# Rotary self-attention of the second layer rebuilt in transposed layout, with its own normalisation

## What was changed

The separate normalisation block before the rotary attention goes, and `rope_attention` does the normalisation itself: the statistics and the rows as before, and the turning of each group of four tiles between its matmuls. Queries and keys are projected with channels on partitions, for 512 rows at once, and each twice: once with the weights and once with a copy of them whose two halves are exchanged. The rotation is then, for queries and for keys, two `scalar_tensor_tensor` from PSUM on VectorE (add the bias, multiply by cosine or signed sine) and a sum. The softmax scale is folded into the query's angles. Value and output weights are multiplied into one matrix once per launch, and the value bias goes through the output weights into the bias that is added to X. The probabilities stay unnormalised, are turned by VectorE and weigh the values in 32x128 tiles, one for each sequence. ScalarE divides by the sums; GpSimd adds the result to X for the first three blocks, VectorE does both for the last. Most buffers come in pairs. In the diff, lines of the kernel above that are taken out are not shown again, but for one.

```diff
--- before.py
+++ after.py
@@ -1393,233 +1393,259 @@
     sem = lambda n: cx.enter_context(nc.semaphore(f"{name}_{n}"))
...
+    names = ("merged", "wvo_ready", "bias_ready", "xb_ready", "xnt_ready", "qk_mm", "turned", "q_roped", "k_roped",
+             "v_mm", "v_ready", "scored", "max_ready", "exp_done", "rsum_ready", "p_turned", "o_mm", "o_scaled",
+             "x_updated")
     s = {n: sem(n) for n in names}
     TB = 4
     NBLK = T // TB
...
+    WB = TB * P
+    stage = norms.stages
+    norms.stages += 1
     with ExitStack() as mem:
         sb = lambda n, sh, d=F32: mem.enter_context(nc.sbuf_tensor(f"{name}_{n}", sh, d))
         ps = lambda n, sh: mem.enter_context(nc.psum_tensor(f"{name}_{n}", sh, F32))
...
+        wqk, wvt, wo, bqk, bv, bo = (W[n] for n in ("wqk", "wvt", "wo", "bqk", "bv", "bo"))
...
+        parts = [[sb(f"part{m}{n}", [P, WB]) for n in range(2)] for m in range(2)]
+        roped = [[sb(f"roped{m}{n}", [P, WB]) for n in range(2)] for m in range(2)]
+        v = [sb(f"v{n}", [P, TB, D]) for n in range(2)]
+        nmax, sums, rsum = ([sb(f"{k}{n}", [P, TB]) for n in range(2)] for k in ("nmax", "sums", "rsum"))
+        pr, prT = ([sb(f"{k}{n}", [P, TB, S]) for n in range(2)] for k in ("pr", "prT"))
+        o_rows = sb("o_rows", [P, TB, D])
+        xt_ps = ps("xt_ps", [P, WB])
+        qk_ps = [ps(f"qk_ps{m}", [P, WB]) for m in range(4)]
+        v_ps, sc_ps, o_ps = ps("v_ps", [P, TB, D]), ps("sc_ps", [P, 512]), ps("o_ps", [P, TB, P])
         block = mem.enter_context(nc.Block())
+        quads = [slice(S * b, S * b + S) for b in range(BT)]
+        group = lambda i: slice(i * WB, (i + 1) * WB)
+        angles = lambda n, m: con[n][:, m * S:(m + 1) * S].unsqueeze(1).broadcast_to([P, WB // S, S])
         @block.tensor
         def _(pe):
             W["wait"](pe)
...
+            def merge_weights():
+                nc.tensor.matmul(o_ps[:, 0, :], wvt[:, :], wo[:, :], start=True, stop=True)
+                nc.tensor.matmul(o_ps[:, 1, :], bv[:, 0:1].broadcast_to([P, P]), wo[:, :], start=True,
+                                 stop=True).then_inc(s["merged"], 1)
+            def turn_rows(i):
+                pe.wait_ge(norms.xn_dve, stage * NBLK + i + 1)
+                pe.wait_ge(norms.xn_act, stage * NBLK + i + 1)
+                wait(pe, s["xnt_ready"], i)
+                for t in range(TB):
+                    last = nc.tensor.transpose(xt_ps[:, t * P:(t + 1) * P], XN[:, TB * i + t, :], con["ident"])
+                last.then_inc(norms.xt_ready, 1)
+            def project(i, m):
+                if m == 0:
+                    pe.wait_ge(s["xnt_ready"], i + 1)
+                wait(pe, s["turned"], 4 * (i - 1) + m + 1)
+                nc.tensor.matmul(qk_ps[m][:, :], wqk[:, m, :], XNT[:, group(i)], start=True,
+                                 stop=True).then_inc(s["qk_mm"], 1)
+            def values(i):
+                if i == 0:
+                    pe.wait_ge(s["wvo_ready"], 1)
                 wait(pe, s["v_ready"], i)
...
+                for t in range(TB * i, TB * i + TB):
+                    last = nc.tensor.matmul(v_ps[:, t % TB, :], XNT[:, t * P:(t + 1) * P], wvo[:, :], start=True,
+                                            stop=True)
+                last.then_inc(s["v_mm"], 1)
             def score(i):
...
+                pe.wait_ge(s["q_roped"], i + 1)
+                pe.wait_ge(s["k_roped"], i + 1)
                 wait(pe, s["exp_done"], TB * i)
                 for t in range(TB):
...
+                    for b, r in enumerate(quads):
+                        c = slice(P * t + S * b, P * t + S * b + S)
+                        last = nc.tensor.matmul(sc_ps[r, S * t:S * t + S], roped[0][i % 2][:, c], roped[1][i % 2][:, c],
                                                 start=True, stop=True)
                 last.then_inc(s["scored"], 1)
             def weigh(i):
...
+                pe.wait_ge(s["p_turned"], i + 1)
                 pe.wait_ge(s["v_ready"], i + 1)
...
+                if i == 0:
+                    pe.wait_ge(s["wvo_ready"], 1)
+                    pe.wait_ge(s["bias_ready"], 1)
+                wait(pe, s["o_scaled"], i)
                 for t in range(TB):
...
+                    for r in quads:
+                        last = nc.tensor.matmul(o_ps[r, t, :], prT[i % 2][r, t, :], v[i % 2][r, t, :], start=True,
+                                                stop=True)
                 last.then_inc(s["o_mm"], 1)
...
+            merge_weights()
+            turn_rows(0)
             for i in range(NBLK):
...
+                project(i, 0)
+                project(i, 1)
+                if i:
+                    score(i - 1)
+                project(i, 2)
+                project(i, 3)
+                values(i)
                 if i + 1 < NBLK:
...
+                    turn_rows(i + 1)
+                if i:
+                    weigh(i - 1)
+            score(NBLK - 1)
+            weigh(NBLK - 1)
         @block.scalar
         def _(act):
+            W["wait"](act)
             def place(i):
...
+                act.wait_ge(norms.xt_ready, stage * NBLK + i + 1)
+                nc.scalar.copy(XNT[:, group(i)], xt_ps[:, :]).then_inc(s["xnt_ready"], 1)
+            def values(i):
+                act.wait_ge(s["v_mm"], i + 1)
+                wait(act, s["o_mm"], i - 1)
+                nc.scalar.copy(v[i % 2][:, :, :], v_ps[:, :, :]).then_inc(s["v_ready"], 1)
             def exponentials(i):
...
+                act.wait_ge(s["max_ready"], i + 1)
+                wait(act, s["p_turned"], i - 1)
+                wait(act, s["rsum_ready"], i - 1)
                 for t in range(TB):
...
+                    nc.scalar.activation(pr[i % 2][:, t, :], sc_ps[:, S * t:S * t + S], ACT.Exp,
+                                         bias=nmax[i % 2][:, t:t + 1],
+                                         accum_out=sums[i % 2][:, t:t + 1]).then_inc(s["exp_done"], 1)
+            def scaled(i):
                 act.wait_ge(s["o_mm"], i + 1)
...
+                act.wait_ge(s["rsum_ready"], i + 1)
+                wait(act, s["x_updated"], i)
+                for t in range(TB):
+                    last = nc.scalar.activation(o_rows[:, t, :], o_ps[:, t, :], ACT.Identity,
+                                                scale=rsum[i % 2][:, t:t + 1])
+                last.then_inc(s["o_scaled"], 1)
+            nc.scalar.activation(table[:, 0:1], con["positive"], ACT.Sqrt)
+            act.wait_ge(s["merged"], 1)
+            nc.scalar.copy(wvo[:, :], o_ps[:, 0, :]).then_inc(s["wvo_ready"], 1)
+            act.wait_ge(norms.square_ready, stage + 1)
+            nc.scalar.activation(rstd[:, :], rvar[:, :], ACT.Sqrt).then_inc(norms.rstd_ready, 1)
+            act.wait_ge(norms.shift_ready, stage + 1)
+            for t in range(TB - 1, T, TB):
+                nc.scalar.activation(XN[:, t, :], X[:, t, :], ACT.Identity, bias=shift[:, t:t + 1],
+                                     scale=rstd[:, t:t + 1]).then_inc(norms.xn_act, 1)
             place(0)
...
+            nc.scalar.activation(table[:, 1:2], con["positive"], ACT.Exp, scale=-1.0)
             for i in range(NBLK):
+                values(i)
+                if i + 1 < NBLK:
+                    place(i + 1)
+                if i:
+                    scaled(i - 1)
                 exponentials(i)
...
         @block.gpsimd
         def _(pool):
...
+            for i in range(NBLK - 1):
+                pool.wait_ge(s["xb_ready"], 1)
+                pool.wait_ge(s["o_scaled"], i + 1)
+                xb = X[:, i * TB:(i + 1) * TB, :]
+                nc.gpsimd.tensor_tensor(xb, o_rows[:, :, :], xb, ALU.add).then_inc(s["x_updated"], 1)
         @block.vector
         def _(dve):
             W["wait"](dve)
...
+            for t in range(T):
+                last = nc.vector.bn_aggr(mv[:, t, :], norms.stats[:, t, :])
+            chain = Chain(dve, norms.step, norms.steps)
+            chain.then(last)
+            chain.then(nc.vector.tensor_scalar_add(rvar[:, :], mv[:, :, 1], EPS))
+            nc.vector.reciprocal(rvar[:, :], rvar[:, :]).then_inc(norms.square_ready, 1)
+            norms.steps += chain.n
+            dve.wait_ge(norms.rstd_ready, stage + 1)
+            nc.vector.scalar_tensor_tensor(shift[:, :], mv[:, :, 0], -1.0, rstd[:, :], ALU.mult,
+                                           ALU.mult).then_inc(norms.shift_ready, 1)
+            for i in range(NBLK):
+                for t in range(TB * i, TB * i + TB - 1):
+                    last = nc.vector.tensor_scalar(XN[:, t, :], X[:, t, :], mv[:, t, 0:1], rstd[:, t:t + 1],
+                                                   ALU.subtract, ALU.mult)
+                last.then_inc(norms.xn_dve, 1)
+            dve.wait_ge(s["merged"], 1)
+            nc.vector.tensor_tensor(bias[:, :], o_ps[:, 1, :], bo[:, :], ALU.add).then_inc(s["bias_ready"], 1)
+            dve.wait_ge(s["bias_ready"], 1)
```

(115 more changed lines are left out.)

46 lines of the change are left out of this document (2 added, 44 removed).

## The program it belongs to

```python
def _rope(x):                      # x: (64, 32, 128), half = 64
    cos, sin = (jnp.cos(ang), jnp.sin(ang))      # ang: (32, 64)
    x1, x2 = (x[..., :half], x[..., half:])
    return jnp.concatenate([x1 * cos - x2 * sin, x1 * sin + x2 * cos], axis=-1)

def _L1_attn_ref(x, w_qkv, b_qkv, w_o, b_o, ...):
    qkv = x @ w_qkv.T + b_qkv
    Q, K, V = jnp.split(qkv, 3, axis=-1)
    Q, K = (_rope(Q), _rope(K))
    k = min(TOP_K, S)              # 32 of 32: attn_bias is 0 everywhere
    logits = jnp.einsum('bqd,bkd->bqk', Q, K) * scale + attn_bias
    attn = jax.nn.softmax(logits, axis=-1)
    return jnp.einsum('bqk,bkd->bqd', attn, V) @ w_o.T + b_o

x = x + _L1_xattn_ref(_layernorm(x), ctx_512, ...)
x = x + _L1_attn_ref(_layernorm(x), L1_attn_w_qkv, ...)
x = x + _L1_ffn_ref(_layernorm(x), ...)
```

## Where the time went without the edit

| what | value |
|---|---|
| median time, 3 executions | 1136.65 us |
| profiled execution, its own time | 1137.67 us |
| profiled execution, span of the profile | 1135.9 us |
| PE busy | 919.1 us (81%) |
| DVE busy | 787.8 us (69%) |
| ACT busy | 638.2 us (56%) |
| POOL busy | 653.8 us (58%) |
| stretch 897 to 950 us: PE, DVE, ACT, POOL busy | 24.05, 32.40, 11.49, 15.30 of 53 us |
| the same stretch: granted TensorE clock | 0.76 of full speed |

### Its profile

How to read it: one execution, slowest core, us unless ns; L and a number is a source line. 1 busy time by engine, 2 the same in 40 slices (tenths; PEclk the granted TensorE clock), 3 DMA queues, 4 the chain that set the end, 5 groups by cost and what they waited for, 6 DMA issues and landing times. The chain is left out here.

```text
span 1135.9 us, 39968 instructions
## 1 busy us (share of the span) xinstructions
PE 919.1 (81%) x14428; PEld 791.6 (70%) x14429; DVE 787.8 (69%) x1782; ACT 638.2 (56%) x2010; POOL 653.8 (58%) x717
## 2 busy tenths in 40 slices
PE   2799999999689999796993899998999445549983
PEld 1678877788578889654992788787877334439872
DVE  6678788878677777653647688887888664566544
ACT  2788988888534444342422788888888321214330
POOL 4888888888222222134752888888887132027772
PEclk9899999999899999976996899999999776559996
DMA  7111111110400000010125110111110000101124
GB/s 225 35 26 39 37 31 25 37 37 2 168 2 1 0 0 0 1 38 14 49 77 220 44 37 24 37 37 30 26 37 3 2 1 1 37 17 49 51 47 134
DMA packets 24521, 47.67 MB, mean 42 GB/s; under 512 B 4800, under 2 KB 16576, under 8 KB 23808
## 3 DMA queue, kind: packets, MB, share of 16 engines
q1 hardware_dynamic: 20480, 38.56, 11.3%
q0 software_dynamic: 3968, 8.13, 2.6%
HBM read 39.47 MB, written 7.21 MB: 41 GB/s over the span
## 5 line engine op out<-in xcount | busy, mean ns | idle before, releaser
L428 ACT ACTIVATE x_probs<-x_sc,x_nmax 128x257 f32<-128x257 f32 x512 | 236.0, 474 | 66.8 <-DVE x_nmax L495 64.3
L572 PE MATMUL x_sc<-x_kt,x_qbd 128*128 128x257 f32 x1024 | 252.5, 390 | 4.3 <-ACT x_probs L428 2.8
L503 DVE STREAM_TRANSPOSE x_probsT<-x_probs 128x512 f32<-128x512 f32 x256 | 179.5, 701 | 82.5 <-ACT x_probs L428 79.3
L572 PEld LDWEIGHTS x_sc<-x_kt,x_qbd 128*128 128x128 f32 x1024 | 179.2, 191 | 39.0 <-ACT x_probs L428 13.4
L495 DVE TENSOR_REDUCE x_nmax<-x_sc 128x2 f32<-128x514 f32 x256 | 164.8, 673 | 22.9 <-PE x_sc L572 22.2
L307 POOL TENSOR_TENSOR x_qbd<-x_qt,consts 128x512 f32<-128x512 f32 x128 | 136.1, 1063 | 41.5 <-DVE x_qt L449 11.1
L408 ACT COPY cross_vb<-x_vs 32x512 f32<-32x512 f32 x192 | 117.4, 611 | 3.2
L591 PE MATMUL x_oacc<-x_probsT,cross_vb 128*32 128x32 f32 x8192 | 98.0, 199 | 11.2 <-DVE x_probsT L503 10.5
L428 ACT ACTIVATION_READ_ACCUMULATOR x_probs<-x_sc,x_nmax 128x1 f32 x512 | 103.9, 203 | 0.0
L1226 POOL DMA_INDIRECT f_rows<-inbox,source x62 | 63.8, 1030 | 69.4 <-POOLq L962 48.5
L558 PE MATMUL x_pj<-cross_ctx_hl,cross_whi 128*128 128x258 f32 x256 | 81.6, 340 | 25.9 <-POOL cross_ctx_hl L204 23.9
(11 more groups left out here) (227 smaller groups left out, 1847.8 us busy)
## 6 DMA issues: line engine op xcount, KB each, us to landing
cross_ctx_raw<-in_ctx SPq DMA_DIRECT2D x64, 258.0 KB, 3.8
w<-in_f_w SPq DMA_DIRECT2D x1, 3456.0 KB, 12.9
w<-in_f_w SPq DMA_DIRECT2D x1, 3072.0 KB, 10.6
inbox<-rows SPq DMA_DIRECT2D x2, 1024.0 KB, 4.5
rows<-f_outbox SPq DMA_DIRECT2D x8, 256.0 KB, 4.1
w<-in_f_w SPq DMA_DIRECT2D x1, 1728.0 KB, 18.6
w<-in_f_w SPq DMA_DIRECT2D x1, 1536.0 KB, 13.9
x<-in_x SPq DMA_DIRECT2D x2, 512.0 KB, 4.6
```

The lines of the kernel that those rows point to most:

```text
L428: nc.scalar.activation(probs[q][:, j, :], sc[j // 2][:, j % 2, 0:KV], ACT.Exp, bias=nmax[q][:, j:j + 1], accum_out=sums[q][:, j:j + 1]).th ...
L503: nc.vector.transpose(probsT[q][:, 2 * h:2 * h + 2, :], probs[q][:, 2 * h:2 * h + 2, 0:256]).then_inc(s["p_transposed"], 1)
L572: last = nc.tensor.matmul(sc[j // 2][:, j % 2, 0:KV], qbd[p][:, b, G * j:G * (j + 1), :], KT[p][:, b, 0:KV], start=True, stop=True)
```

## Timing with the edit

The kernel now needs 3.2% less time.

The changed kernel takes 1101.24 us (median; 1100.87 to 1102.59) against 1137.43 us beside it. The ratio is 0.9678, with a 95% interval of 0.965 to 0.9706. That is 36.2 us less, inside the predicted range (1089 to 1109 us) and 4 us above the 1097 us forecast.

What follows compares the result with a forecast made beforehand. It took hand-overs between engines, none full, as the bound. First rotation held until 898 us, about 7 us to the second block's queries, three 7.3 us periods and a 3 us drain end at 930: 1136.65 - 40, predicted 1097 us, range 1089 to 1109.

Steps and rivals of the forecast that it cites:

- The stage: Cross-attention's last statistics to the first of the expert stage's input, 889.9 to 970.2 us, some 80 us, no engine full.
- The wait of 8 us: In each 16 us block before the change, TensorE idles 8 us waiting for GpSimd's spread matrix.
- The slow sine products: Two sine products on VectorE at 1.77 us each, stretched beside GpSimd's cosine product; such a pass takes 0.69 us elsewhere.
- The new period: Each block of the changed stage takes 7.3 us, with some 6.5 us of work on TensorE.
- one more projection: The change adds one projection on TensorE; a 512-column product costs about 0.9 us, and four are counted per block.
- The sum: The stage's start, three periods of 7.3 us and a drain end at 930 us, saving 40 us.
- The bias sum: At the stage's start, the bias sum over X, 2.3 us, holds the first rotation until 898 us.
- the second block's queries: After the bias sum, about 7 us pass until the second block's queries.
- the drain: Work at the stage's end, after three periods of 7.3 us: about 3 us.
- stretching its passes: GpSimd's additions can stretch VectorE by 1 to 3 us.
- The way to the other side: TensorE stays at 1.2 GHz, weighings run one by one: 20 us per block, kernel near 1150 us; slower given 0.02.
- the milder form: Slow TensorE clock or serial weighing alone, giving 1105 to 1115 us.

## Afterwards

### Why the prediction was right

**The main cause.** The 38.5 us that the stage lost (80.3 to 41.8 us) came from breaking a ring of waits between VectorE and TensorE, and the largest part of it that was measured was rotating queries and keys in the layout in which they are scored. With the old rotation alone put back into the changed kernel the stage took 61.6 us, 19.8 us more, and the kernel 1118.28 us: half of the stage's gain in the profiled execution, and 17 of the 36.2 us by the medians. There TensorE waited at least 4.3 us in each block for VectorE's rotation, then turned its result and weighed at 1.2 GHz and began the next projection there, and VectorE waited up to 5.5 us for that projection. The changed kernel projects queries and keys twice each, but needs no turning of them, and TensorE is busy in 6.62 of the 7.09 us of a period.

How much of the 19.8 us belongs to the layout alone is not shown. In that experiment TensorE turned before it weighed the block before and projected the next block behind both; an order that projects ahead, as the kernel before did, was not run with it.

**How the parts add up.** One path through the measured kernels is: the stage before, 80.3 us; with merged weights and tiled weighing alone 73.0; with all of the change but the rotation 61.6; with all of it 41.8. The steps are 7.3, 11.4 and 19.8 us. The middle step holds the interleaved order, the pairs of buffers, the unnormalised probabilities, GpSimd's additions and the own normalisation, among smaller changes. The normalisation is worth 2.2 us in the changed kernel: with a separate normalisation block the stage took 44.0 us. The others were not taken apart. The parts are not additive: the new weighing is worth 7.3 us in the old kernel, while the old weighing costs 15.1 us when put back into the new one (56.9 us), 10 us of that in the last two blocks, where no projection fills the waits, and part of it because its spread stood behind GpSimd's addition.

**How the rotation's 19.8 us divide.** Moving the old rotation's cosine product from GpSimd to VectorE took 4.2 us off the stage; filling TensorE's waits with surplus products, which kept its clock at 1.00, took 4.6 us off. These were not run together. The two sizes come from one profiled execution each. The rest, some 11 us if they add, was not isolated; the trace shows VectorE and TensorE taking turns.

**The stage.** The prediction put the change between 889.9 and 970.2 us, bound by hand-overs with no full engine. Right: TensorE was busy 37.84 of the stage's 80.31 us, and over the whole kernel its busy time fell 5 us, the time 36.

**The wait of 8 us.** It put TensorE's idling before each weighing down to GpSimd's spread of the probabilities. The spread was 1.94 of the 8.03 us. With merged weights and tiled weighing in the kernel before, and so without a spread, TensorE still waited 6.01 us, and the kernel gained 10 us. In the kernel before the finished exponentials stood 3.3 us behind the next block's sine products on VectorE. In the changed kernel spread and slow sine products are both gone, so the misreading did not show in the time.

**The slow sine products.** It read 1.77 us a piece as two passes stretched beside GpSimd. The sum of the two was right, the picture half right: one waits out GpSimd's instruction (2.8 to 2.9 us), the other runs at its normal 0.69 us, and all eight took 0.69 us once the cosine product was on VectorE. The Trainium skill, "SBUF — State Buffer", section "Who interferes with whom", calls the ports that the two engines share an exclusive lock held for a whole instruction. The durations agree: nearly all of the stretching falls on one of the two products.

**The new period.** It took 7.3 us per block: 6.5 us of work on TensorE, 5.7 on VectorE, and the weighing waiting for probabilities that queue behind the keys' rotation. Measured: 7.09 us, with 6.62 us busy on TensorE and 5.50 on VectorE. The mechanism is right too: with the turning of rows taken out of the loop, 0.60 us of TensorE's work in each block, the period stayed at 7.08 us and TensorE's wait for the turned probabilities grew from 0.47 to 0.90 us. Its words count one more projection; its sum has the four 512-column products that run, a query and a key product more than before, at 0.9 us each where they took 0.99.

**The sum.** It forecast 40.1 us for the stage (889.9 to 930) and it took 41.8. The terms are less good than their total. The bias sum came when expected. From there it gave 7 us to the second block's queries: their projection began after 4.6 us and they were rotated after 8.1. Three periods took 21.3 us against 21.9. Then it gave 3 us to the drain, the work behind the last period: counted from those two events it took 7.9 or 4.4 us. On either count the drain is the most mis-sized term, and on the first a start that was 2.4 us too long hid half of it, which is luck.

At the start the first four projections took 5.57 us, for TensorE had been waiting and was granted 0.65 of its clock, where two projections later take 1.98. Here are the timeline lines of the changed kernel for the start:

```profile
897.32 5.57 PE L1450 MATMUL a_qk_ps<-xnt,a_wqk 128*128 128x512 f32 x8 [0.68 <-ACT xnt L1509]
...
904.94 1.99 PE L1450 MATMUL a_qk_ps<-xnt,a_wqk 128*128 128x512 f32 x4 [0.72 <-ACT xnt L1509]
```

And for the drain:

```profile
928.92 0.87 DVE L60 BATCH_NORM_STATS2 norm_stats<-x 128x6 f32<-128x128 f32 x4 [1.89 <-POOL x L1561]
...
930.05 1.93 PE L1482 MATMUL a_o_ps<-a_v,a_prT 32*32 32x128 f32 x32 [3.39 <-DVE a_prT L1614]
...
932.05 1.13 DVE L1640 SCALAR_TENSOR_TENSOR x<-a_o_ps,a_rsum,x 128x128 f32<-128x128 f32 x4 [2.00 <-PE a_o_ps L1482]
```

The last scoring began at 926.20 us, and the stage's last statistics ended at 934.09. The last weighing comes after 3.39 us of waiting and takes 1.93 us instead of 1.08. VectorE's statistics of the block before stand ahead of the transpose and waited 1.89 us for GpSimd's addition. The transpose comes 1.1 us after the last exponential. This is where GpSimd's additions touch the path: by a wait of VectorE's, and not by stretching its passes, as the prediction had it (1 to 3 us).

**The other 2.4 us.** The profiled stage began 2.4 us later than before. Over the kernels measured, none of which changes what comes earlier but for the weights and constants loaded, it began between 890.2 and 892.6 us, and with the separate normalisation, which loads the same weights, at 891.2. So the change was not shown to cause it, and the stage's gain of 38.5 us lies within the interval of the measured gain (33 to 40 us, around 36.2).

**The way to the other side.** It priced a TensorE at 1.2 GHz throughout with the tiled weighings one by one, 20 us a period. Neither came. At full clock 32 tiled instructions took 1.08 us, which is 34 ns each, while each is recorded at 268 ns: they overlap. The slow clock is found at the start (0.65 granted) and in the drain (0.50) alone; from 904.9 to 926.3 us it was 1.00. It is the milder form, in two places instead of throughout.

### What to carry to other kernels

Read a stage whose engines are all half idle as a ring, and look for the product whose result has to be turned before it can be used: computing it in the layout of its reader, even with surplus projections, takes two hand-overs out at once (here TensorE's turning and ScalarE's copy of it). Look also at what an engine does just ahead of the result that another waits for: here a wait of 8 us was put down to a step of 1.94 us, and 3.3 us of it were another block's sine products. Price each removed step by what stands behind it: the same weighing was worth 7.3 us inside the ring and cost 15.1 us when put back outside it. When TensorE waits some microseconds in each round (here 4.3 us and more), count the work right after the wait at the slow clock, also the work that a change leaves there.

### What the runs showed of the hardware

In the changed kernel with the old rotation, surplus TensorE work in a wait shortened the stage by 4.6 us in the profiled executions, since 128-column turning and tiled weighing took 1.09 and 1.08 us after it instead of 1.97 and 1.93. The Trainium skill, "TensorE: Matmul & The Clock Gate", section "What's actually happening", gives an idle array 1.2 GHz and a busy one 2.4; the two sets of durations agree with that.

GpSimd's 128x1024 product beside two 128x512 products on VectorE took 3.47 us on VectorE, where the two without it take 1.29 us, and 2.35 us on GpSimd. All of it done by VectorE took 2.4 us, from the start of the cosine product to the end of the sine products. The offload was a loss even before counting its hand-over.
